# Four items a round on TensorE, and gathered rows in four buffers, in a mixture-of-experts stage

### What is the reference?

```python
# x: (1024, 512); E = 64, K = 8, inner size 256
shared = silu(x @ shared_wg.T) * (x @ shared_wu.T) @ shared_wd.T
topw, topi = top_k(sigmoid(x @ gate_w.T), K)
topw = topw / topw.sum(-1, keepdims=True)
# for each expert e, over the tokens that chose it:
g, u = silu(xe @ expert_wg[e].T), xe @ expert_wu[e].T
out_e = (g * u) @ expert_wd[e].T
# each token: x + shared + sum over its 8 experts of topw * out_e
```

### Which lines change?

`U` stays 8 for the other engines; TensorE's loop gets its own `UPE = 4`, so its code holds four items and the loop turns twice as often. `xg` has four buffers a half in place of eight, so four fewer items' buffers are zeroed (8 `blank` calls in place of 16), and the gathers go to `item.k % 4`. GpSimd gathers for item k+4 in place of k+6, four items ahead of the loop in place of six, and waits for the turn of item k in place of k-2 before it reuses a buffer. VectorE loads the fields of two further items a part in place of four.

```diff
-U = 8
-NX, NW, NY = 8, 4, 8
-AHEAD = 6
+U, UPE = 8, 4
+NX, NW, NY = 4, 4, 8
+AHEAD = 4
...
-            def __init__(self, it, k, values):
-                self.i, self.it = U * it + k, it
+            def __init__(self, it, k, values, u=U):
+                self.i, self.it = u * it + k, it
                 self.k, self.par, self.q, self.w = k, k % 2, k % U, k % NW
-                self.turn, self.wturn = it + k // U, (U // NW) * it + k // NW
+                self.xq, self.turn, self.wturn = k % NX, (u // NX) * it + k // NX, (u // NW) * it + k // NW
...
-        def items(eng, it, first, n, tab=0):
-            v = load(eng, itab[0:1, bass.ds(it * (4 * U) + 4 * (first + 1) + tab, 4 * n)])
-            return {first + j: Item(it, first + j, v[4 * j:4 * j + 4]) for j in range(n)}
+        def items(eng, it, first, n, tab=0, u=U):
+            v = load(eng, itab[0:1, bass.ds(it * (4 * u) + 4 * (first + 1) + tab, 4 * n)])
+            return {first + j: Item(it, first + j, v[4 * j:4 * j + 4], u) for j in range(n)}
...
-        def rounds(eng, n, fn):
-
-            with eng.Fori(0, steps) as it:
-                for part in range(0, U, 4):
-                    with eng.If(it * U + part < n + 1):
+        def rounds(eng, n, fn, u=U):
+
+            with eng.Fori(0, NI // u + 1) as it:
+                for part in range(0, u, 4):
+                    with eng.If(it * u + part < n + 1):
                         fn(it, part)
...
-                nc.gpsimd.indirect_dma_start(tile.xg[item.q][:, :], None, d.xn,
+                nc.gpsimd.indirect_dma_start(tile.xg[item.xq][:, :], None, d.xn,
                                              bass.IndirectOffsetOnAxis(ig[item.q][:, tile.half:tile.half + 1], 0),
-                                             bounds_check=T - 1, oob_is_err=False).then_inc(tile.s_g[item.q], 16)
+                                             bounds_check=T - 1, oob_is_err=False).then_inc(tile.s_g[item.xq], 16)
...
-                        before(pool, "xT", its[k - 1])
+                        before(pool, "xT", its[k + AHEAD - NX + 1])
                         gather_ready(its[k + AHEAD])
...
-                its.update(items(dve, it, part + AHEAD, 4, TAB2))
+                its.update(items(dve, it, part + 6, AHEAD - 2, TAB2))
...
-                its = items(pe, it, part - 1, 7)
+                its = items(pe, it, part - 1, 7, u=UPE)
...
-            rounds(pe, n, part_of)
+            rounds(pe, n, part_of, UPE)
```

More of the change, by code:

```diff
@@ L1270, in stage_b @@
         block = ctx.enter_context(nc.Block(no_gpsimd_drain=True))
-        steps = NI // U + 1
         BOUNDED = "the plan bounds them"
         class Item:
-            def __init__(self, it, k, values):
-                self.i, self.it = U * it + k, it
+            def __init__(self, it, k, values, u=U):
+                self.i, self.it = u * it + k, it
                 self.k, self.par, self.q, self.w = k, k % 2, k % U, k % NW
-                self.turn, self.wturn = it + k // U, (U // NW) * it + k // NW
+                self.xq, self.turn, self.wturn = k % NX, (u // NX) * it + k // NX, (u // NW) * it + k // NW
                 self.valid, self.two, cb, self.more = values
@@ L1682, in turn_x @@
             def turn_x(item, tile):
-                pe.wait_ge(tile.s_g[item.q], ((item.turn if tile.half == 0 else item.cbq) + 1) * 16)
+                pe.wait_ge(tile.s_g[item.xq], ((item.turn if tile.half == 0 else item.cbq) + 1) * 16)
                 done(pe, tile, "xT_low", item, 1)
                 for c in range(DC):
-                    last = tr(xt_ps[tile.half][:, c * P:(c + 1) * P], tile.xg[item.q][:, c * P:(c + 1) * P], ident)
+                    last = tr(xt_ps[tile.half][:, c * P:(c + 1) * P], tile.xg[item.xq][:, c * P:(c + 1) * P], ident)
                 last.then_inc(tile.s["xT"], 1)
```

### Where does the old version spend its time?

The page is one execution under the profiler, slowest core; times in us unless marked ns, Lnnn a source line. Parts: engine busy times, 40 slices in busy tenths (PEclk is TensorE's granted clock), DMA queues, the critical chain, the costliest instruction groups (busy, mean ns, idle before and its releaser), DMA issues. The chain is left out here.

```text
span 1294.3 us, 31761 instructions
## 1 busy us (share of the span) xinstructions
PE 1232.1 (95%) x9834; PEld 926.6 (72%) x9835; DVE 735.1 (57%) x1513; ACT 593.2 (46%) x1184; POOL 394.9 (31%) x312
## 2 busy tenths in 40 slices
PE   7999999999999999999999789999999999999993
PEld 5888787887877877877785447666677676667661
DVE  5354765756746657466556656656555555655550
ACT  2443443333434434344342165666655656656551
POOL 0001021030120110300203243457554755656442
PEclk8999999999999999999999999999999999999996
DMA  7632200210101102101012176999999999999886
GB/s 235 274 126 35 69 19 19 69 36 30 58 19 54 34 19 69 36 20 59 10 51 67 66 264 221 325 322 334 310 300 282 318 322 329 356 271 322 262 233 105
DMA packets 67657, 205.44 MB, mean 159 GB/s; under 512 B 16095, under 2 KB 18527, under 8 KB 57456
## 3 DMA queue, kind: packets, MB, share of 16 engines
q1 hardware_dynamic: 43680, 159.78, 34.2%
q0 software_dynamic: 23888, 44.40, 16.2%
HBM read 177.32 MB, written 37.03 MB: 166 GB/s over the span
## 5 line engine op out<-in xcount | busy, mean ns | idle before, releaser
L462 POOL TENSOR_TENSOR rstd<-vep,half 128x1 f32<-128x1 f32 x32 | 20.7, 647 | 555.9 <-DVE vep L639 555.9
L992 PE MATMUL bank<-ch,wkh 128*128 128x256 f32 x512 | 158.0, 309 | 4.8 <-DVE prob L764 2.5
L564 ACT ACTIVATE kt<-bank,colb 128x256 f32<-128x256 f32 x128 | 60.5, 473 | 222.3 <-PE bank L994 222.3
L1678 PE MATMUL ebank<-guh,xth 128*128 128x512 f32 x380 | 154.7, 407 | 1.4 <-DVE xtl L1558 0.8
L1553 DVE TENSOR_TENSOR gul<-wgu,guh 128x2048 fp32r<-128x2048 f32 x54 | 123.9, 2294 | 55.6 <-ACT guh L1469 47.8
L1397 POOL DMA_INDIRECT xg<-xn_rows,ig x95 | 122.8, 1293 | 86.2 <-issue 61.1
L1680 PE MATMUL ebank<-guh,xtl 128*128 128x512 f32 x380 | 149.1, 392 | 0.0
L1679 PE MATMUL ebank<-gul,xth 128*128 128x512 f32 x380 | 148.3, 390 | 0.0
L994 PE MATMUL bank<-ch,wkl 128*128 128x256 f32 x512 | 145.5, 284 | 0.0
L993 PE MATMUL bank<-cl,wkh 128*128 128x256 f32 x512 | 145.4, 284 | 0.0
L1708 PE MATMUL ebank<-wd,ht 128*128 128x512 f32 x292 | 134.3, 593 | 0.8 <-ACT ht L1454 0.8
(11 more groups left out here) (248 smaller groups left out, 2465.6 us busy)
## 6 DMA issues: line engine op xcount, KB each, us to landing
wgu<-in_egu SPq DMA_DIRECT2D x54, 1024.0 KB
wd<-in_edn SPq DMA_DIRECT2D x54, 512.0 KB
sgu<-in_egu SPq DMA_DIRECT2D x17, 1024.0 KB
craw<-in_ctx SPq DMA_DIRECT2D x32, 514.0 KB, 3.3
sdn<-in_edn SPq DMA_DIRECT2D x17, 512.0 KB
wqkv<-in_wqkv SPq DMA_DIRECT2D x1, 3072.0 KB, 18.4
second_sums<-x1b SPq DMA_DIRECT2D x9, 256.0 KB, 4.5
xa<-in_x SPq DMA_DIRECT2D x8, 256.0 KB, 2.7
```

What stands on the lines that cost most here:

```text
L992: mm(out, wkh[:, c, w], h[:, c, :], start=c == 0, stop=False)
L1678: mm(out, ah[:, c, :], bh[:, c, :], start=c == 0, stop=False)
```

### How fast was the old version?

| | |
|---|---|
| time, median of 3 runs | 1282.28 us |
| profiled execution, span | 1294.3 us |
| TensorE busy in it | 1232.1 us (95%) |
| VectorE, ScalarE, GpSimd busy | 57%, 46%, 31% |
| tiles whose hidden rows TensorE turned, 795 to 1270 us | 92 (184 products of line 1692, two a tile) |
| gathers, 795 to 1270 us | 84, 1320 ns each on GpSimd |
| bytes moved by DMA, 800 to 1250 us | 140.77 MB, mean 313 GB/s; the indirect DMAs' queue 37.89 MB, 38.1% of the engines' time |
| instruction fetch of the first kind, whole program | 65 packets, 1.06 MB |
| the same, 800 to 1250 us | 2 packets, 0.03 MB |

### Did it help?

The kernel now needs 1.5% more time.

The changed kernel took 1301.86 us (median of 4 runs, 1297.21 to 1306.12) against 1282.24 us: the ratio is 1.015, 95% interval 1.0119 to 1.0181, so it is slower by about 20 us. The forecast was 1282 us, and its range ended at 1291 us.

The account below looks back on a forecast made before the run. The prediction took TensorE to set the pace, with the DMA engines close behind at a share of about 1. Its terms summed as 1282.3 - 0.5 + 0.5 = 1282.3 us; it predicted 1282 us, within 1276 to 1291 us.

Parts of the forecast that it names:

- The shorter loop of TensorE: TensorE's loop of four items: same products and register loads per four items, halved code saves no visible instruction fetch; 0.
- Half the zeroing of buffers: Eight `blank` calls fewer, about 4.3 us of ScalarE, but beside TensorE's 10.46 us of shared products; counted 0.
- VectorE's fewer register loads: VectorE loads eight fewer registers a part; of TensorE's 2.1 us waiting for hidden rows, 0.5 us given back.
- The late gathers: Gathers issued about 2.6 items before TensorE needs them, in place of 4.6; a few may come late: +0.5 us.
- The way in which it could end slower: Gathers land late with DMA at a share of 1; chance 0.25 for slower by over 0.3%.
- Its larger case: Gathers land 2 us late for one item in five, 14 items of 71: about 1310 us.
- Its smaller case: Half of the 2 us gather delay, at a third of the items: 1290 us or so.

### Why was the prediction wrong?

**The cause.** The change made GpSimd gather four items ahead in place of six. That alone, with eight buffers and eight items a round on TensorE, took 1300.59 us, against 1301.86 us for the whole change and 1282.24 us for the kernel before; with five items ahead the kernel took 1280.75 us. The time from a gather's issue to its turn fell from a median of 25.4 us to 12.4 us and to 5.2 us at the shortest, while gathers take 6.8 us in the median and up to 10.6 us to land. Eight gathers came visibly late. The load on the DMA engines is the other half of the cause: with the same lead of four, but only a quarter of the gate and up weights loaded, gathers landed in 4.8 us in the median, none was late, and the kernel took 1283.17 us.

**The shorter loop of TensorE, counted as 0: right, as far as a run beside late gathers can tell.** With the loop put back to eight items the kernel took 1302.58 us.

**Half the zeroing of buffers, counted as 0: right.** It ran beside TensorE's shared products, and the first expert product started at 763.7 and 765.3 us in the profiles with four buffers, at 762.6 to 764.5 us in four with eight.

**VectorE's fewer register loads, counted as -0.5 us: cannot be told.** The lead alone has the same fewer loads and is 1.4% slower, and with five ahead the time is equal to that before within its interval.

**The late gathers, counted as +0.5 us: this is the step that failed.** With the lead alone this term measured 18.4 us. The forecast put the time from issue to need at 13 us less 2 us, and the landing within "some 10 us"; the medians were 12.4 and 6.8 us, so both averages were fair. But it had only 1 us between the two and priced the overlap of their tails at half a microsecond. Two things made the tails meet:

- The lead was counted in items of TensorE, while GpSimd was taken to issue 2 us behind it. Before the worst gather GpSimd issued the two scatters of a two-tile item (1.90 and 1.56 us) and stood 3.38 us, most of it loading registers, so that gather went out 5.2 us before it was needed and landed after 8.9 us.
- The evidence for a prompt landing was that GpSimd seldom waited for an older scatter: 5 times, held against some 90. GpSimd takes that wait once an item, so it was 5 of about 70. It is also a wait for scatters, not for gathers, and only counts from when GpSimd arrives. A late GpSimd gives a scatter time to land and takes the same time from its next gather, so that few such waits may be a sign of lag; no run tests that.

**What a late gather costs was left out.** From the first gate and up product to the last product, TensorE's idle time rose from 4.9 to 19.5 us; waits for gathers are 10.9 us of that, and stops before turns of hidden rows most of the rest. Besides, between these two products the granted clock fell to its lower level twice in the changed kernel, for 6.8 us each, once within a wait of 3.77 us for a gather and once 1.6 us behind one of 2.03 us, and never in the kernel before. Half speed for 13.6 us is worth about 6.8 us (an estimate: 13.6 x 1/2). Together 14.6 + 6.8 = 21.4 us of the 24.3 us by which the stage grew in the profiles; the other 3 us are not accounted for. The item with the 3.77 us stop took 12.4 us in place of 5.6 us: the stop is little more than half of what it cost. Not every such stop brought the clock down: with the lead alone it was at its lower level for 3.4 us behind a stop of 2.63 us, and not at all behind stops of 2.31 and 3.09 us.

**The way in which it could end slower** named the right mechanism, gathers that land late with the DMA engines full. Its larger case, one late item in five at 2 us each, gave 1310 us. Its smaller case, half of the delay at a third of the items, was put at 1290 us, which its own terms do not give: a third of 14 items at 1 us is 1287 us, a third of 71 items at 1 us is 1306 us. In the three profiles with a lead of four and all weights loaded, 8, 14 and 11 gathers were late, by 1.1 to 1.4 us on average. So waits alone would have made 11 to 15 us, and that the time fell between the two cases is in part luck: the clock and the stops, which neither case had, add some of it. The sum gave this mechanism half a microsecond, though the DMA engines had a share of 1 in the trace before.

**What stays open.** The stops before turns of hidden rows at the start of a part of four items (4.4 us in the changed kernel, and 3.8 us with a lead of four and a lighter DMA load, where no gather was late) go with gathers that land just in time, as 15 of 19 against 4 of 83 cases show; no run isolates them. The profile before was 14 us slower than all others ahead of the expert stage, about 6 us of it in idle time of TensorE, without a difference in the code there that could make it so.

### What carries over to other kernels?

Measure the lead of a prefetch from issue to need in the trace, transfer by transfer, and hold its shortest values against the longest landing times; medians, and a count in items, hide the overlap. Where the shortest lead is well above the longest landing, as with six items here (16.7 us against 7.0 us with the lighter DMA load), lead can be given up. Where the two ranges meet, only the transfers one by one tell: with five items (9.7 us against 11.0 us), and with four items and a lighter DMA load (4.1 us against 7.9 us), no gather was late, while four items under the full load (5.2 us against 10.6 us) made eight late and cost 1.5%. A late transfer costs its wait, may cost a stop behind it, and, behind the longest waits, sometimes TensorE's clock. Where the DMA engines are full, leave an item of lead in hand: here five items were as good as six.

### What did the runs show of the hardware?

- A gather of 128 rows of 2 KB landed in 6.8 to 8.0 us in the median, up to 12.1 us, with the DMA engines at a share of about 1, and in 4.8 us, up to 7.9 us, at a share of about 0.8.
- In a stop of 3.77 us TensorE's granted clock went to the lower level for 6.8 us, and four down products took 3.62 us in place of 1.88 us. Stops of 2.31 and 3.09 us in another kernel were followed by no such fall.
- The first product of a part of four items, behind loads of TensorE's registers, started 0.43 us after its predecessor in 79 of 83 cases where the rows turned just before had landed at least 2 us ahead of their turn. Where they had landed later, it took longer in 15 of 19, up to 2.31 us (seen together, not shown by a run of its own).
